# Second slot pass of a two-layer kernel: accumulator held in PSUM, half-sized logits ring, other engines for three sums

**Profiler page.** The page is one execution under the profiler, slowest core; times in us unless marked ns, Lnnn a source line. Parts: engine busy times, 40 slices in busy tenths (PEclk is TensorE's granted clock), DMA queues, the critical chain, the costliest instruction groups (busy, mean ns, idle before and its releaser), DMA issues.

```text
span 530.5 us, 8263 instructions
## 1 busy us (share of the span) xinstructions
PE 444.8 (84%) x2732; PEld 352.0 (66%) x2732; DVE 416.2 (78%) x672; ACT 237.0 (45%) x509; POOL 367.0 (69%) x239
## 2 busy tenths in 40 slices
PE   3949998987554769999999968989973999989895
PEld 2938988876433535455545427879963999979875
DVE  6584776624886389999999957995989877898995
ACT  1155566448732455666666645511560333213430
POOL 5327664617760168999999995940678999999920
PEclk9957999998886889999999999998987999999998
DMA  7822333312110399960000000000000000000042
GB/s 218 247 89 62 86 84 70 54 36 56 50 51 0 148 193 131 271 129 0 0 0 0 1 0 2 0 11 1 1 0 1 1 1 1 0 0 1 0 159 80
DMA packets 29190, 29.65 MB, mean 56 GB/s; under 512 B 3827, under 2 KB 24819, under 8 KB 28518
## 3 DMA queue, kind: packets, MB, share of 16 engines
q1 hardware_dynamic: 26886, 24.58, 19.0%
q0 software_dynamic: 2272, 4.66, 3.8%
HBM read 20.37 MB, written 8.86 MB: 55 GB/s over the span
## 4 chain that ended last, share of the span: by engine, by line
POOL 37%; DVE 11%; PE 9%; issue 6%; ACT 2%; POOLq 0%; DVEq 0%
POOL l_Z L1054 10%; POOL prod L1094 9%; POOL l_Z L1050 8%; POOL l_q L1101 5%; PE l_acc L1434 5%; DVE prod L1272 2%; DVE l_xs L1296 2%; PE l_acc L1521 1%; DVE sc L1278 1%; POOL l_ew L1084 1%; POOL sc L1106 1%; DVE xn L1272 1%; PE l_acc L1397 1%; ACT sc L1207 1%; POOL l_ew L1086 1%
## 5 line engine op out<-in xcount | busy, mean ns | idle before, releaser
L1397 PE MATMUL l_acc<-l_Z,l_xs 128*128 128x512 f32 x128 | 64.6, 628 | 7.1 <-POOL l_Z L1054 6.9
L1050 POOL TENSOR_TENSOR l_Z<-l_Z,l_am 128x1024 f32<-128x1024 f32 x32 | 61.2, 1913 | 5.9 <-DVE g_ffn L1237 5.3
L325 POOL DMA_INDIRECT l_xg<-l_x_d,l_source x39 | 37.7, 968 | 38.6 <-DVE l_source L739 17.4
L1094 POOL TENSOR_TENSOR prod<-sc,l_v 128x2048 f32<-128x2048 f32 (+15 forms) x16 | 60.0, 3752 | 5.1 <-ACT sc L1210 3.2
L1054 POOL TENSOR_TENSOR l_Z<-l_Z,l_sr 128x1024 f32<-128x1024 f32 x32 | 61.4, 1917 | 1.5 <-DVE l_sr L1243 1.5
L1465 PE MATMUL l_lg<-xhl,ph 128*128 128x256 f32 (+1 forms) x128 | 48.7, 380 | 0.0
L464 PE MATMUL l_lg<-l_xT,l_wj 128*128 128x128 f32 x312 | 44.4, 287 | 4.9 <-DVE l_fu L769 3.4
L464 PEld LDWEIGHTS l_lg<-l_xT,l_wj 128*128 128x128 f32 x312 | 39.2, 197 | 9.4 <-DVE l_wj L775 6.4
L1137 ACT ACTIVATE l_Z<-l_Z 128x1024 f32<-128x1024 f32 x32 | 33.9, 1060 | 24.9 <-POOL l_Z L1050 24.9
L1385 PE MATMUL l_lg<-ph,l_xth 128*128 128x512 f32 x64 | 43.4, 678 | 1.8 <-DVE g_ffn L1237 1.7
L1130 ACT ACTIVATE l_Z<-l_lg 128x1024 f32<-128x1024 f32 x32 | 32.7, 1023 | 24.9 <-PE l_lg L1388 24.9
(11 more groups left out here) (313 smaller groups left out, 1205.4 us busy)
## 6 DMA issues: line engine op xcount, KB each, us to landing
l_y_d<-l_yo SPq DMA_DIRECT2D x39, 64.0 KB, 1.5
a_qkv_d<-sc SPq DMA_DIRECT2D x2, 1024.0 KB, 4.8
x_res<-in_x SPq DMA_DIRECT2D x4, 256.0 KB, 3.8
sc<-in_gating SPq DMA_DIRECT2D x1, 1024.0 KB, 7.8
sc<-in_up SPq DMA_DIRECT2D x1, 1024.0 KB, 10.2
l_x_d<-xn SPq DMA_DIRECT2D x4, 256.0 KB, 6.2
prod<-in_phiT SPq DMA_DIRECT2D x1, 1024.0 KB, 4.9
a_qkv_d<-prod SPq DMA_DIRECT2D x1, 1024.0 KB, 8.7
```

Of the source, the lines that this page charges most:

```text
L1050: nc.gpsimd.tensor_tensor(zhalf(v), zhalf(v), over_slots(am, v), ALU.subtract).then_inc(zs, 1)
L1094: nc.gpsimd.tensor_tensor(prod[:, k, :, off:], sc[:, t:t + 1, off:].broadcast_to([P, HD, SEQ - off]), vv[:, :, 0:SEQ - off], ALU.mult).the ...
L1397: last = nc.tensor.matmul(acc_p[:, n, :], xs[:, k, :], Z[:, k, n * BANK:(n + 1) * BANK], start=False, stop=True, skip_group_check=True)
```

**Old kernel.**

| | value |
|---|---|
| runs | 534.5, 532.52, 534.36 us |
| profiled execution, its time / its span | 532.32 us / 530.5 us |
| granted TensorE clock, mean | 0.939 |
| PE busy | 444.8 us (84%) |
| DVE busy | 416.2 us (78%) |
| POOL busy | 367.0 us (69%) |
| ACT busy | 237.0 us (45%) |
| chain that ended last | POOL 37%, DVE 11%, PE 9% |

**Reference program.**

```python
# attention over 44 shifted keys; offsets >= N read zeros
scores = stack([einsum('bhnd,bhnd->bhn', q, shift(k, off)) * scale for off in OFFSETS], -1)
attn   = softmax(scores + pos_bias.T[None, :, None, :], axis=-1)
out    = sum(attn[..., i:i+1] * shift(v, off) for i, off in enumerate(OFFSETS) if off < N)
# slots: 64 experts x 32 slots, 2048 tokens
logits = (einsum('tzd,ed->tze', x, phi_w) + phi_b).reshape(t, z, n, p)
D = softmax(logits, axis=3)          # first slot pass
C = softmax(logits, axis=2)          # second slot pass: over the 64 experts
Y = einsum('tznp,npH->tzH', C, Y_tilde)
x = x + (out * gate @ w_out + b_out) * silu(Y)
```

**Change tried.**

- The accumulator of the attention lies wholly in four PSUM banks, and VectorE adds whole products; GpSimd adds none. The logits ring is two banks (eight steps of 512 columns a chunk) instead of four (four steps of 1024).
- The sums over partitions are written as 128 x 64 instead of 128 x 256 (eight matmuls of 64 columns and one of zeros, instead of two of 256), inverted there, and spread to 128 x 256 by four more matmuls (`spread`), which stand between the second and third of the eight steps of the next logits.
- GpSimd sums half of every chunk, and the 17 rows of `sc`; VectorE's reduction of them goes, and their reciprocal is taken in chunk 5. VectorE does the whole subtraction of the maximum, in two parts, and the products can begin after the first part's exponential.
- Logarithms of the counts of merged offsets are added to the bias ahead of the first slot pass, in place of nine multiplications of rows behind the exponential.
- TensorE's matmuls of the output bias wait for the attention's result.

```diff
-HELPED = (0, 1, 2, 3, 4, 7)
-PV_MADE = (0, 3, 2, 2, 3, 3, 3, 0)
-PV_ADDED = ((0, 0), (1, 1), (1, 1), (1, 1), (1, 2), (1, 2), (2, 2), (0, 0))
-SHARED = [s for s in range(NS) if len(MEMBERS[s]) > 1]
+PV_MADE = (1, 2, 2, 2, 3, 3, 3, 0)
+PV_ADDED = ((0, 1), (1, 1), (1, 1), (1, 1), (1, 2), (1, 2), (1, 2), (0, 0))
+ROWS_OF = (slice(0, 5), slice(5, NS))
+RECIP_AT = 5
...
-acc_p = c.enter_context(nc.psum_tensor("l1_acc", [P, 4, BANK], F32))
-lg = c.enter_context(nc.psum_tensor("l1_lg", [P, 4, BANK], F32))
+banks = c.enter_context(nc.psum_tensor("l1_banks", [P, 8, BANK], F32))
+acc_p, lg = banks[:, 0:4, :], banks[:, 4:8, :]
...
+QC = CH // XPT
+den_c, inv_p = acc_p[:, 0, 0:QC], acc_p[:, 0, CH:2 * CH]
 y_p = acc_p[:, 1, 0:2 * HOUT]
-HP = HD // 2
-acc_top = acc_p[:, 2:4, :].rearrange("p b q -> p (b q)").rearrange("p (d n) -> p d n", d=HP)
-acc_low = acc[:, HP:HD, :]
+acc_all = banks[:, 2:6, :].rearrange("p b q -> p (b q)").rearrange("p (d n) -> p d n", d=HD)
 lgj = lg[:, :, :].rearrange("p b (j d) -> p (b j) d", d=D)
-lgb = lambda n: lg[:, 2 * (n % 2):2 * (n % 2) + 2, :].rearrange("p b q -> p (b q)")
+lgb = lambda n: lg[:, 2 + n % 2, :]
+row_sums = kk[:, 0:4, :]
...
+        link(nc.gpsimd.memset(replicate[:, :, :], 0.0))
+        for g in range(XPT):
+            own = slice(g * SLOTS, (g + 1) * SLOTS)
+            link(nc.gpsimd.tensor_copy(replicate[own, g, :], same_slot[own, :, :].rearrange("p g s -> p (g s)")))
+        pool.sem_inc(consts, 1)
...
         def half_sums(c, k):
-            pool.wait_ge(exb, 4 * c + 2)
-            if not isinstance(c, int) or c >= 2:
+            pool.wait_ge(exb, 8 * c + 4)
+            if c >= 2:
...
         def value_products(t, k):
             off = OFFS[t]
+            pool.wait_ge(sc_ready, 1 if t < ROWS_OF[0].stop else 2)
             if t >= 2:
                 pool.wait_ge(pv_add, t - 1)
             nc.gpsimd.tensor_tensor(prod[:, k, :, off:], sc[:, t:t + 1, off:].broadcast_to([P, HD, SEQ - off]),
                                     vv[:, :, 0:SEQ - off], ALU.mult).then_inc(pv_prod, 1)
-            pool.wait_ge(pv_prod, t + 1)
-            if t == 0:
-                nc.gpsimd.tensor_copy(acc_low, prod[:, k, HP:HD, :]).then_inc(pv_low, 1)
+        def row_sum(step):
+            if step == 0:
+                pool.wait_ge(sc_ready, 2)
+                link(nc.gpsimd.tensor_tensor(row_sums, sc[:, 0:4, :], sc[:, 4:8, :], ALU.add))
+            elif step < 3:
+                link(nc.gpsimd.tensor_tensor(row_sums, row_sums, sc[:, 4 * step + 4:4 * step + 8, :], ALU.add))
             else:
-                pool.wait_ge(pv_low, t)
-                nc.gpsimd.tensor_tensor(acc_low[:, :, off:], acc_low[:, :, off:], prod[:, k, HP:HD, off:], ALU.add).then_inc(pv_low, 1)
-        half_sums(0, 0)
-        pool.wait_ge(m_ready, 1)
-        nc.gpsimd.tensor_tensor(sc[:, 0:NS // 2, :], sc[:, 0:NS // 2, :], over_s(m, NS // 2), ALU.subtract).then_inc(sc_sub, 1)
-        half_sums(1, 1)
-        pool.wait_ge(sc_ready, 1)
-        for c in range(1, NC):
-            half_sums(c, c % 2) if c > 1 and c in HELPED else None
+                link(nc.gpsimd.tensor_tensor(row_sums[:, 0:2, :], row_sums[:, 0:2, :], row_sums[:, 2:4, :], ALU.add))
+                link(nc.gpsimd.tensor_tensor(den, row_sums[:, 0, :], row_sums[:, 1, :], ALU.add))
+                nc.gpsimd.tensor_tensor(den, den, sc[:, NO, :], ALU.add).then_inc(den_sum, 1)
+        for c in range(NC):
+            half_sums(c, c % 2)
+            row_sum(c - 1) if 1 <= c <= 4 else None
             for t in range(sum(PV_MADE[:c]), sum(PV_MADE[:c + 1])):
                 value_products(t, t % 2)
...
+        nc.scalar.activation(W[:, :], W[:, :], ACT.Ln).then_inc(bias_logs, 1)
...
+        act.wait_ge(bias_ready, 1)
...
         for n in range(2):
...
-        def exp_b(c, k):
-            for n in range(4):
-                act.wait_ge(lgb_ready, 4 * c + n + 1)
+        def exp_b(c, k, parts=range(8)):
+            for n in parts:
+                act.wait_ge(lgb_ready, 8 * c + n + 1)
                 act.wait_ge(yb_ready, c + 1) if n == 0 else None
-                nc.scalar.activation(E[k][:, 4 * n:4 * n + 4, :].rearrange("p j q -> p (j q)"), lgb(n), ACT.Exp).then_inc(exb, 1)
+                nc.scalar.activation(E[k][:, 2 * n:2 * n + 2, :].rearrange("p j q -> p (j q)"), lgb(n), ACT.Exp).then_inc(exb, 1)
...
-        exp_b(1, 1)
-        act.wait_ge(sc_sub, 2)
-        nc.scalar.activation(sc[:, :, :], sc[:, :, :], ACT.Exp).then_inc(sc_exp, 1)
-        act.wait_ge(sc_exp, 1)
-        for s in SHARED:
-            last = nc.scalar.activation(sc[:, s, :], sc[:, s, :], ACT.Copy, scale=W[:, s:s + 1])
-        last.then_inc(sc_ready, 1)
+        for n in range(2):
+            exp_b(1, 1, range(4 * n, 4 * n + 4))
+            act.wait_ge(sc_sub, n + 1)
+            nc.scalar.activation(sc[:, ROWS_OF[n], :], sc[:, ROWS_OF[n], :], ACT.Exp).then_inc(sc_ready, 1)
         y_copy(0, 0)
...
+        dve.wait_ge(bias_logs, 1)
+        nc.vector.tensor_tensor(mb[:, :], mb[:, :], W[:, :], ALU.add).then_inc(bias_ready, 1)
...
-        nc.vector.tensor_tensor(sc[:, NS // 2:, :], sc[:, NS // 2:, :], over_s(m, NS - NS // 2), ALU.subtract).then_inc(sc_sub, 1)
+        for part in ROWS_OF:
+            nc.vector.tensor_tensor(sc[:, part, :], sc[:, part, :], over_s(m, part.stop - part.start), ALU.subtract).then_inc(sc_sub, 1)
         def add_pv(t, k):
             dve.wait_ge(pv_prod, t + 1)
             off = OFFS[t]
             if t == 0:
-                nc.vector.tensor_copy(acc_top, prod[:, k, 0:HP, :]).then_inc(pv_add, 1)
+                nc.vector.tensor_copy(acc_all, prod[:, k, :, :]).then_inc(pv_add, 1)
             else:
                 dve.wait_ge(pv_add, t)
-                nc.vector.tensor_tensor(acc_top[:, :, off:], acc_top[:, :, off:], prod[:, k, 0:HP, off:], ALU.add).then_inc(pv_add, 1)
+                nc.vector.tensor_tensor(acc_all[:, :, off:], acc_all[:, :, off:], prod[:, k, :, off:], ALU.add).then_inc(pv_add, 1)
         def sums_b(c, k):
-            dve.wait_ge(exb, 4 * c + 4)
-            mine = slice(NPT // 2 if c in HELPED else 0, NPT)
-            nc.vector.tensor_reduce(esum[:, k, :], E[k][:, mine, :].rearrange("p j q -> p q j"), AX.X, ALU.add).then_inc(sum_ready, 1)
-        def weigh(c, k):
+            dve.wait_ge(exb, 8 * c + 8)
+            nc.vector.tensor_reduce(esum[:, k, :], E[k][:, NPT // 2:, :].rearrange("p j q -> p q j"), AX.X, ALU.add).then_inc(sum_ready, 1)
+        def invert(c, k):
             dve.wait_ge(den_ready, c + 1)
-            nc.vector.reciprocal(inv_p, den_p).then_inc(inv_ready, 1)
-            dve.wait_ge(inv_ready, c + 2)
+            nc.vector.reciprocal(inv_c[:, k, :], den_c).then_inc(inv_c_ready, 1)
+        def weigh(c, k, cols_of=slice(0, CH)):
+            dve.wait_ge(inv_ready, c + 1)
             for n in range(4):
-                part = E[k][:, 4 * n:4 * n + 4, :]
-                nc.vector.tensor_tensor(part, part, inv_p.unsqueeze(1).broadcast_to([P, 4, CH]), ALU.mult).then_inc(ct, 1)
-        def weigh_by_tile(c, k):
-            dve.wait_ge(den_ready, c + 1)
-            for t in range(TPB):
-                cols_of = slice(t * P, (t + 1) * P)
-                nc.vector.reciprocal(inv_p[:, cols_of], den_p[:, cols_of]).then_inc(inv_ready, 1)
-                dve.wait_ge(inv_ready, c + 2 + t)
-                for n in range(4):
-                    part = E[k][:, 4 * n:4 * n + 4, cols_of]
-                    nc.vector.tensor_tensor(part, part, inv_p[:, cols_of].unsqueeze(1).broadcast_to([P, 4, P]), ALU.mult).then_inc(ct, 1)
-        sums_b(0, 0)
-        weigh(0, 0)
-        dve.wait_ge(sc_ready, 1)
-        link(nc.vector.tensor_reduce(den, sc[:, :, :].rearrange("p s n -> p n s"), AX.X, ALU.add))
-        link(nc.vector.reciprocal(den, den))
+                part = E[k][:, 4 * n:4 * n + 4, cols_of]
+                nc.vector.tensor_tensor(part, part, inv_p[:, cols_of].unsqueeze(1).broadcast_to([P, 4, cols_of.stop - cols_of.start]), ALU.mult).then_inc(ct, 1)
         added = 0
-        for c in range(1, NC):
+        for c in range(NC):
             before, after = PV_ADDED[c]
             if c == NC - 1:
                 dve.wait_ge(pv_add, NO)
-                over_h = den.unsqueeze(1).broadcast_to([P, HP, SEQ])
-                nc.vector.tensor_tensor(acc[:, 0:HP, :], acc_top, over_h, ALU.mult)
-                dve.wait_ge(pv_low, NO)
-                nc.vector.tensor_tensor(acc_low, acc_low, over_h, ALU.mult).then_inc(att_ready, 1)
+                nc.vector.tensor_tensor(acc[:, :, :], acc_all, den.unsqueeze(1).broadcast_to([P, HD, SEQ]), ALU.mult).then_inc(att_ready, 1)
             sums_b(c, c % 2)
             for t in range(added, added + before):
                 add_pv(t, t % 2)
-            weigh(c, c % 2) if c < NC - 1 else weigh_by_tile(c, c % 2)
+            invert(c, c % 2)
+            if c < NC - 1:
+                weigh(c, c % 2)
+            else:
```

(110 more changed lines are left out.)

**Effect.** The kernel now needs 0.62% less time.

| | before | changed |
|---|---|---|
| median of 20 runs | 534.38 us (532.52 to 535.85) | 531.12 us (527.72 to 533.11) |
| ratio | | 0.9938, 95% interval 0.9923 to 0.9954 |
| profiled execution, its time / its span | 532.32 / 530.5 us | 527.72 / 526.0 us |
| granted TensorE clock, mean | 0.939 | 0.946 |
| busy: PE, DVE, POOL, ACT | 444.8, 416.2, 367.0, 237.0 us | 448.3, 407.5, 348.4, 239.9 us |

What follows compares the result with a forecast made beforehand. It took TensorE as the limit of the second slot pass. Gains of 6 us at the head and 2.7 in five chunks make 8.7; less 0.8 and about 1, net 7 us: 527.4 us, range 523.0 to 532.0.

Steps and rivals of the forecast that it cites:

- The head of the pass: Second slot pass, ahead of chunk 1: work leaves the path, so the weighing of chunk 1 comes 6 us earlier.
- The five chunks: Weighing of chunk 1 to that of chunk 6: 16.7 us a chunk, 83.5 us, 2.7 less than before.
- TensorE stays the limit and gets dearer: Second slot pass, per chunk: twelve matmuls of 64 columns at 0.11 to 0.2 us each, less two of 256.
- the strongest way to slower: Chunks: addition awaiting GpSimd's product delays spread and logits; 1.3 us a chunk, half the head gain: 537 us; slower 0.07.
- The end: End of the second slot pass: spread stands between denominators and last outputs, giving back 0.8 us.
- The start of the first slot pass: Ahead of the first slot pass: ScalarE takes logarithms before the exponentials, giving back about 1 us.

Runs made afterwards that it cites:

- both edits made: Changed kernel with GpSimd's row sums behind the value products and VectorE's reciprocal ahead of the addition: median 527.77 us, ratio 0.9882 to the kernel before.

**Why the prediction was wrong in size.**

The forecast was 527.4 us, 7 us faster; measured were 531.12 us, 3.3 us faster. Direction and range held, the size did not. In what follows, a chunk is 256 tokens of the second slot pass, weighing is VectorE's multiplication of a chunk's exponentials, and the spread is the four small matmuls of the change that widen the reciprocal again.

- **The head of the pass** was forecast 6 us shorter. From the start of VectorE's maximum to the weighing of chunk 1 it took 33.97 us instead of 39.06: 5.1 us, so the reading held and the size was 0.9 us too large. Of the parts that leave the path there, the nine row multiplications (3.71 us in the chain of waits) are worth little by themselves: in the kernel before with them alone replaced by logarithms, the weighing of chunk 1 came 1.23 us earlier, and the time from the maximum to the end was only 0.48 us shorter. What each of the other parts brought was not run.
- **The five chunks: the step that failed.** The prediction said "TensorE stays the limit and gets dearer" and "I estimate 16.7 us a chunk: five chunks take 83.5 us, 2.7 less than before". They took 86.61 us, 0.45 more than the 86.16 of before. TensorE's own share had been overestimated: with VectorE's reciprocal moved ahead of its addition, the first two of the five chunks took 16.31 us with TensorE busy throughout, 0.6 more than the 15.69 of before and not 1.0. But TensorE was not the limit. In chunks 2 to 4 of the changed kernel VectorE waited 2.94, 2.87 and 3.96 us for a value product of GpSimd before an addition; behind the addition stood the reciprocal, behind the reciprocal, in TensorE's order, the spread and six of the next chunk's eight logit steps. That closed a loop through GpSimd, VectorE, TensorE and ScalarE of 17.3 us. The sum that gave 527.4 had no term for this wait.
- **This loop, in which a late product of GpSimd holds up TensorE's next logits, is the main cause of the measured outcome.** It is shown by an edit that changes only the order of two VectorE instructions: with the reciprocal ahead of the addition the five chunks took 82.94 us, near the forecast 83.5, and the median fell from 531.12 to 526.5 us. A second edit, which also takes the small matmuls from TensorE, agrees: with the reciprocal of 256 columns back and no spread they took 82.87 us, and the median 525.09 us, though VectorE then has 1.2 us more a chunk. That the first edit comes so near the forecast is in part luck: TensorE's own chunk is shorter than forecast, and the last of the five, at 17.06 us, is longer, as TensorE waited 1.2 us there for VectorE's sum. The prediction named this loop as the strongest way to slower, at 1.3 us a chunk above its figure; it came, at 0.6 us (86.61 / 5 = 17.3 against 16.7).
- **GpSimd's row sums** make the product late: put behind the products they cut the first three of the five chunks to 16.3 us, but pushed the lateness into the next one (18.89 us), and the median was 528.28 us. The prediction did not price them in a chunk: GpSimd's sums of half a chunk of 4.4 us, a step of the row sums of 2.3 us and the product of 3.8 us run in series from the fourth of eight exponentials.
- **The end** was forecast 0.8 us longer and was 2.34 longer. To the weighing of chunk 7 it is 1.30: the last two additions are twice as wide (2.03 us against 1.23), the spread takes 1.20, the shorter reciprocal and one multiplication instead of two return 0.7. The other 1.04: before, TensorE began the outputs of chunk 6's second tile as soon as it had the sums, 1.04 us ahead of the weighing; now they stand behind the spread and begin with the weighing (505.37 and 505.40 us).
- **The start of the first slot pass** was forecast 1 us dearer. GpSimd's first shift did move from 189.54 to 190.29 us. But the pass as a whole became 0.50 us shorter: in both traces of the kernel before the granted clock fell at 195 to 201 us (0.67 and 0.76 in two windows of 3 us in the one, 0.91 and 0.52 in the other), and in the six traces with logarithms it stayed 1.00. TensorE had stood idle for 2.34 us just before in either form. Why it fell only in the one is open. So this term was missed too, and by luck it missed in favour of the total.

The sum by the traces: 5.09 less, 0.45 and 2.34 more, 0.50 less, together 2.8 us; the medians give 3.3. The rest may lie in the stretch between the first pass and the maximum, whose code is unchanged. It took 58.2 us in five of the eight traces and 56.6 in three, the changed kernel's among them; one group of 16 matmuls there took 4.76 us (4.59 in one trace) in the five and 3.08 in the three. The granted clock from 360 to 370 us of the span was 0.83 to 0.85 in the five and 1.00 in the three. With two traces of the kernel before, both at 58.2, that this share belongs to the change is not shown.

ScalarE's logarithm costs a table load of 1.28 us and 0.22 us of work ahead of the exponential's own table. By the Trainium skill, "ScalarE: Activation LUTs", section "What ACT_TABLE_LOAD costs", the load is about 1283 ns: the trace agrees. The page adds a drain of about 1380 ns to every switch; here the next activation starts right behind the load (load at 183.97 for 1.28 us, logarithm at 185.27), so the measurement decides and the switch costs 1.3 us. As part of that fell into ScalarE's idle time ahead of its first copy of logits, 0.75 us reached GpSimd.

**What to carry to other kernels.**

A wait in one engine's order holds everything behind it: before putting a small instruction that waits for another engine ahead of independent work, follow what that other engine waits for, all the way round the loop. What feeds the engine that sets the pace belongs ahead of what is only due some time, as the swap of two VectorE instructions (4.6 us) shows. And when an engine is busy all the time in some chunks, count its loop also for the chunks after the change; fewer microseconds on two engines (VectorE 8.7, GpSimd 18.6 less busy) brought 3.3.

**What the runs showed of the hardware that was not expected.**

- The reciprocal of 64 columns took 0.56 us and that of 256 columns 1.76 us; the four matmuls that spread it (eight records) took 1.0 to 1.1 us by the profile and held the next logits by 0.92 us (419.99 to 420.91 us), by 0.81 where TensorE did not wait ahead of them (with both edits made, 419.65 to 420.46 us). The sums in eight matmuls of 64 columns plus one of zeros took about 0.5 us (from 433.89 to 434.38 us), against two of 256 columns in about 0.7 (from 424.80 to 425.48 us in the kernel before). Together that is the 0.6 us by which TensorE's chunk grew.
- GpSimd's products do not follow their size: in the trace of the changed kernel 2016 elements took 4.48 us and 2024 elements 3.76, 1984 took 4.41 and 2000 took 3.71. They differ in the offset of the rows read and written: 4 and 8 against 3 and 6, and the kernel before shows the same pairs (4.53 and 4.49 against 3.76 and 3.71). The Trainium skill, "GPSIMD Engine Reference", section "3.1 Elementwise — side-by-side cycle accounting", has 4497 ns for an addition of 2048 elements, 1.96 times VectorE's 2293; the first kind agrees (VectorE's addition of 2032 took 2.28 us), the second is faster. The reason is not shown.
- TensorE's granted clock fell or held at the same place of unchanged code from trace to trace, and the stretch behind the first pass took 58.2 or 56.6 us with it; a trace of each kernel must be cut into stretches before two spans are compared.
